# Building neighbour lists and a matvec row block by row block beside loading, in a graph-layer kernel

**Profile.** One profiled execution on the slowest core, in us unless ns is written; L12 is line 12 of the kernel. 1 busy time (PEld: TensorE's weight loads), 2 busy tenths in 40 slices (PEclk: granted clock), 3 DMA queues, 4 the chain that ended last, 5 costly groups with the idle time before them and its releaser, 6 DMA issues.

```text
span 549.9 us, 13907 instructions
## 1 busy us (share of the span) xinstructions
PE 413.3 (75%) x5444; PEld 282.9 (51%) x5444; DVE 364.3 (66%) x820; ACT 155.7 (28%) x272; POOL 260.1 (47%) x304
## 2 busy tenths in 40 slices
PE   0864645665868489998989999898989924895991
PEld 0863644554867334444445444454544513794891
DVE  0664765667978816668677676766867785458747
ACT  5484666572557311011111110111110000111112
POOL 1515655565005236777776776777776441000000
PEclk9866565556555689999989999999998975698796
DMA  7979999866003449888987888898987400000001
GB/s 272 285 258 319 330 318 281 296 251 219 4 4 110 157 159 342 322 342 314 348 329 292 299 316 301 337 340 312 344 334 251 162 14 6 7 4 2 2 4 39
DMA packets 34486, 118.60 MB, mean 216 GB/s; under 512 B 13008, under 2 KB 19280, under 8 KB 21456
## 3 DMA queue, kind: packets, MB, share of 16 engines
q0 software_dynamic: 13312, 61.75, 30.4%
q1 hardware_dynamic: 21120, 56.04, 30.3%
HBM read 110.56 MB, written 18.87 MB: 235 GB/s over the span
## 4 chain that ended last, share of the span: by engine, by line
DMA 21%; PE 21%; DVE 20%; issue 15%; POOL 10%; ACT 9%; SPq 3%; POOLq 1%; DVEq 1%; ACTq 0%
DMA slots<-adj 7%; PE bank L1082 6%; PE bank L1084 5%; PE bank L1083 5%; DMA gathered<-xw,gather_idx 5%; DMA listed_f<-adjT,picks 4%; POOL slots L469 4%; POOL gathered L483 4%; DVE slots L695 3%; DMA row<-adj 3%; POOL listed_f L460 3%; ACT slots L537 2%; DVE row L814 2%; ACT row L576 2%; DMA r_pairs<-slots 2%
## 5 line engine op out<-in xcount | busy, mean ns | idle before, releaser
L1096 PE MATMUL bank<-ident,slots 128*128 128x128 f16 x512 | 55.9, 298 | 58.8 <-ACT slots L537 53.1
L1082 PE MATMUL bank<-slots,listed 128*128 128x512 f16 x256 | 97.0, 379 | 0.0
L1083 PE MATMUL bank<-slots,listed 128*128 128x512 f16 x256 | 97.0, 379 | 0.0
L1084 PE MATMUL bank<-slots,listed 128*128 128x512 f16 x256 | 97.0, 379 | 0.0
L1096 PEld LDWEIGHTS bank<-ident,slots 128*128 128x128 f16 x512 | 48.8, 139 | 63.2 <-ACT slots L537 42.2
L469 POOL DMA_INDIRECT slots<-r_pairs,picks x64 | 64.7, 1010 | 32.4 <-issue 19.3
L460 POOL DMA_INDIRECT listed_f<-adjT,picks x64 | 62.8, 981 | 20.7 <-issue 15.5
L483 POOL DMA_INDIRECT gathered<-xw,gather_idx x60 | 57.3, 955 | 25.0 <-issue 14.0
L591 ACT ACTIVATE listed<-listed_f,t_scaled 128x128 f16<-128x128 f32 x64 | 25.0, 400 | 110.1 <-DMA listed_f<-adjT,picks 102.7
L849 DVE SCALAR_TENSOR_TENSOR listed<-listed_f,t_scaled,listed 128x128 f16<-128x128 f32 x64 | 21.5, 351 | 48.1 <-ACT listed L591 46.6
L1082 PE MATMUL bank<-slots,at 128*128 128x64 f16 x512 | 51.3, 199 | 2.6 <-DVE slots L998 2.6
(11 more groups left out here) (193 smaller groups left out, 955.4 us busy)
## 6 DMA issues: line engine op xcount, KB each, us to landing
r_pairs<-slots SPq DMA_DIRECT2D x16, 1024.0 KB, 9.5
slots<-r_pairs SPq DMA_DIRECT2D x16, 1024.0 KB
slots<-adj SPq DMA_DIRECT2D x10, 1024.0 KB, 8.7
row<-adj SPq DMA_DIRECT2D x6, 1024.0 KB, 7.1
listed_f<-adjT SPq DMA_DIRECT2D x16, 64.0 KB, 10.2
own_pairs<-listed SPq DMA_DIRECT2D x16, 64.0 KB, 9.2
own_l<-own_pairs SPq DMA_DIRECT2D x16, 64.0 KB
listed_f<-adjT,picks POOLq DMA_INDIRECT x64
```

The source lines that it names most:

```text
L1082: nc.tensor.matmul(acc, lhs_hi, rhs_hi, start=start, stop=False, skip_group_check=skip)
L1083: nc.tensor.matmul(acc, lhs_hi, rhs_lo, start=False, stop=False, skip_group_check=skip)
L1084: return nc.tensor.matmul(acc, lhs_lo, rhs_hi, start=False, stop=stop, skip_group_check=skip)
L1096: ins = nc.tensor.transpose(banks[t][:, :].bitcast(F16)[:, bass.ts(k, P)], nat[u][:, part, bass.ts(h * KB // 2 + k, P)], ident16[:, :])
```

**Timings so far.**

| what | value |
|---|---|
| measured, median of 3 | 553.81 us |
| profiled execution: its own time / its span | 551.81 us / 549.9 us |
| busy in the span: PE, DVE, ACT, POOL | 413.3, 364.3, 155.7, 260.1 us |
| 50 to 80 us: PE, DVE, ACT, POOL busy; DMA share | 15.78, 18.65, 21.55, 16.94 us; 0.98 |
| 80 to 110 us: the same | 16.68, 17.92, 18.09, 16.33 us; 0.90 |
| 145 to 160 us: the same | 10.72, 11.74, 8.35, 0.00 us; 0.01 |
| 160 to 175 us: the same | 12.29, 14.73, 9.61, 4.63 us; 0.09 |
| granted TensorE clock, 50 to 80 / 145 to 175 / 205 to 220 us | 0.56 / 0.50 / 1.00 |

**Computes.**

```python
def _laplacian(A):
    d = jnp.sum(A, axis=-1); dinv = 1.0 / jnp.sqrt(d)
    return A * dinv[:, None] * dinv[None, :]
S = _laplacian(A)
S = I + t[0] * S + t[1] * (S @ S)         # t = sigmoid(theta)
S = _laplacian(S)                         # needs the row sums of S
mask = rank_of(-S in its row) < 4         # the four largest of each row
x = ((S * mask) @ x) @ W.T + b
...
Ax = A @ x                                # later layers: products with A
```

**Change tried.** The flags are kept in groups of four row blocks, each group in one of two PSUM banks in turn. From round 5 of the loading on, each round also makes the two one-hots of the block five behind it, and TensorE turns them into lists one round later; 22 of the 32 steps are placed so. Each block's entry of the first vector is computed as its row sum comes (`inverse_root` on ScalarE, `entry_pair` on GpSimd), and the first matvec is summed up in PSUM over the rounds, two blocks behind (`first_matvec`). The one-hots move from the memory of `row`, which the loads use, to that of `x1`. The steps done by ScalarE are n % 4 == 3 in place of n % 4 == 1. The last ten list steps run inside the second matvec, and the first unit's split (`split_listed`) comes ahead of that matvec's result on VectorE.

```diff
-        EARLY = 10
+        FIRST = 4
+        GC = FIRST * KB
+        GROUP_BANKS = [banks[4], banks[5]]
+        FLAGS, POS, COUNTS = [[bank[:, at0:at0 + GC] for bank in GROUP_BANKS] for at0 in (0, P, 2 * P)]
+        LISTS = [banks[7][:, 0:KB * KB // 2], banks[4][:, 3 * P:3 * P + KB * KB // 2]]
+        BEHIND = FIRST + 1
+        EARLY = KB - BEHIND
-        sum_out = g_bc[:, N // 2:N].bitcast(F16)
+        sum_out = at[:, HI, :, bass.ts(KB - 1, P)]
-        lower = row[:, 0:lower_w].bitcast(F16).rearrange("p (h k c) -> p h k c", h=3, c=P)
+        onehot_mem = x1_mem[:, :, :].rearrange("p a b -> p (a b)")
+        lower = onehot_mem[:, 0:lower_w].bitcast(F16).rearrange("p (h k c) -> p h k c", h=3, c=P)
         def by_act(n):
-            return n % 4 == 1
+            return n % 4 == 3
 # GpSimd
+            def entry_pair(r):
+                pool.wait_ge(entry_ready, r + 1)
+                col = slice(r, r + 1)
+                step.link(nc.gpsimd.tensor_copy(vec16[:, r, HI:HI + 1], vec[:, col]))
+                nc.gpsimd.tensor_tensor(vec16[:, r, LO:LO + 1], vec[:, col], vec16[:, r, HI:HI + 1], ALU.subtract) \
+                    .then_inc(block_ready, 1)
             for r in range(KB):
+                entry_pair(r)
                 own_lhs(r)
 # ScalarE
+            def inverse_root(r):
+                nc.scalar.activation(vec[:, r:r + 1], c_row[:, r:r + 1], ACT.Sqrt, scale=V_SCALE * V_SCALE / R_SCALE) \
+                    .then_inc(entry_ready, 1)
             for r in range(KB):
                 if r + 1 < KB:
                     row_sums(r + 1)
                 split_hi(r)
+                inverse_root(r)
                 if r >= 1:
                     evacuate(r - 1, 2)
+                if r >= BEHIND and by_act(2 * (r - BEHIND) + 1):
+                    onehots(2 * (r - BEHIND) + 1)
 # VectorE
+            def flag_group(q):
+                ...
+                dve.wait_ge(flags_ready, q + 1)
+                link(nc.vector.tensor_scalar(flags16[:, cols], FLAGS[q % 2], 0.0, None, ALU.is_gt))
+                link(nc.vector.memset(flags16[:, own:own + (FIRST - 1) * (KB + 1) + 1:KB + 1], 0.0))
+                nc.vector.tensor_scalar(pos_f[:, cols], flags16[:, cols], -FAR, FAR, ALU.mult, ALU.add) \
+                    .then_inc(tables_ready, 1)
+            def place_group(q):
+                ...
+                dve.wait_ge(pos_ready, q + 1)
+                ...                                # eight small operations on 128 x 64
+                nc.vector.tensor_scalar(pos, lower16[:, cols], -1.0, None, ALU.mult).then_inc(places_ready, 1)
             for r in range(KB):
                 if r >= 1:
                     evacuate(r - 1, 3)
                 if r + 1 < KB:
                     inverse_sums(r + 1)
                 split_lo(r)
                 evacuate(r, 0)
                 evacuate(r, 1)
+                if r >= FIRST and r % FIRST == 0:
+                    flag_group(r // FIRST - 1)
+                if r >= BEHIND and r % FIRST == 1:
+                    place_group(r // FIRST - 1)
+                if r >= BEHIND:
+                    onehots(2 * (r - BEHIND))
+                    onehots(2 * (r - BEHIND) + 1)
+                if r == KB // 2 + BEHIND + 1:
+                    evacuate_lists(0)
             evacuate(KB - 1, 3)
...
+            flag_group(NG - 1)
+            place_group(NG - 1)
+            count_units()
             matvec_out(0)
             split_vec()
-            for n in range(EARLY, KB + EARLY):
+            for n in range(2 * EARLY, 2 * KB):
                 onehots(n)
-                if n == KB + 2:
-                    evacuate_lists(0)
+            evacuate_lists(1)
+            for b in range(UNIT):
+                split_listed(0, b)
             matvec_out(1)
             split_vec()
-            for n in range(KB + EARLY, 2 * KB):
-                onehots(n)
-            evacuate_lists(1)
-            for b in range(UNIT):
-                split_listed(0, b)
 # TensorE
+            def first_matvec(m):
+                ...
+                for t in range(4):
+                    pe.wait_ge(tp_evac[t], m + 1)
+                pe.wait_ge(block_ready, m + 1)
+                for k, i in [(k, m) for k in range(m + 1)] + [(m, i) for i in range(m)]:
+                    ...                            # the two matmuls of a block, as before
             def row_block(r):
                     if t == 1:
+                        if r >= BEHIND and r % FIRST == 1:
+                            positions(q - 1)
+                        if r > BEHIND:
+                            list_step(2 * (r - BEHIND - 1))
+                            list_step(2 * (r - BEHIND - 1) + 1)
+                        if r >= 2:
+                            first_matvec(r - 2)
-            positions()
-            matvec(0)
-            matvec(1)
+            positions(NG - 1)
+            for m in (KB - 2, KB - 1):
+                first_matvec(m)
+            mark_matvec()
+            for n in range(2 * EARLY - 2, 2 * EARLY):
+                list_step(n)
+            second_matvec()                        # list steps 22 to 31 inside it
             for q in range(CH):
                 spread_g(q)
-            for n in range(KB + EARLY, 2 * KB):
-                list_step(n)
```

More of the change, by code:

```diff
@@ L198, in graph_layers @@
         lower_w, upper_w = 3 * HALF * P // 2, 2 * KB * KB // 2
-        lower = row[:, 0:lower_w].bitcast(F16).rearrange("p (h k c) -> p h k c", h=3, c=P)
-        upper = row[:, lower_w:lower_w + upper_w].bitcast(F16).rearrange("p (h k c) -> p h k c", h=2, c=KB)
+        onehot_mem = x1_mem[:, :, :].rearrange("p a b -> p (a b)")
+        lower = onehot_mem[:, 0:lower_w].bitcast(F16).rearrange("p (h k c) -> p h k c", h=3, c=P)
+        upper = onehot_mem[:, lower_w:lower_w + upper_w].bitcast(F16).rearrange("p (h k c) -> p h k c", h=2, c=KB)
         at_tab = [NT]
@@ L240, in graph_layers @@
         sum_ready = sem("sum_ready")
+        entry_ready = sem("entry_ready")
+        block_ready = sem("block_ready")
         own_ready = sem("own_ready")
@@ L526, in row_sums @@
                     act.wait_ge(r_stored[0], 16)
-                nc.scalar.activation(sum_out if r > DEPTH else nat[u][:, HI, :], rows[u], ACT.Copy,
-                                     accum_out=deg[:, r:r + 1]).then_inc(sum_ready, 1)
+                if r > DEPTH:
+                    junk, src = sum_out, rows[u].rearrange("p (k c) -> p k c", c=P)
+                else:
+                    junk, src = nat[u][:, HI, :], rows[u]
+                nc.scalar.activation(junk, src, ACT.Copy, accum_out=deg[:, r:r + 1]).then_inc(sum_ready, 1)
             def split_hi(r):
@@ L544, in evacuate, with onehots @@
                                banks[t][:, :].bitcast(F16).rearrange("p (k c) -> p k c", c=P)).then_inc(tp_evac[t], 1)
+            act_steps = [0]
+            def onehots(n):
+                act.wait_ge(places_ready, n // (2 * FIRST) + 1)
+                act.wait_ge(onehot_used, n - 2)
+                for k in range(HALF):
+                    nc.scalar.activation(lower[:, n % 3, k, :], iota16, ACT.Square,
+                                         bias=pos_f[:, n * HALF + k:n * HALF + k + 1]).then_inc(act_step, 1)
+                act_steps[0] += HALF
+                act.wait_ge(act_step, act_steps[0])
+                nc.scalar.activation(lower[:, n % 3], lower[:, n % 3], ACT.Relu, bias=one_s[:, 0:1], scale=-1.0) \
+                    .then_inc(onehot_act, 1)
+            def inverse_root(r):
+                nc.scalar.activation(vec[:, r:r + 1], c_row[:, r:r + 1], ACT.Sqrt, scale=V_SCALE * V_SCALE / R_SCALE) \
+                    .then_inc(entry_ready, 1)
             row_sums(0)
@@ L561, in _ @@
             nc.scalar.activation(droot[:, :], deg[:, :], ACT.Sqrt).then_inc(root_out, 1)
+            for n in range(2 * EARLY, 2 * KB):
+                if by_act(n):
+                    onehots(n)
             more = unit_count(act)
             units, total = more + 1, more * KB + KB
[L566 to L581, removed]
             def split_listed(v, b):
@@ L712, in _ @@
[L712 to L745, removed]
@@ L748, in _ @@
[L748 to L768, removed]
@@ L770, in _ @@
[L770 to L776, removed]
@@ new lines, in count_units @@
+            def count_units():
+                link(nc.vector.tensor_reduce(red[:, 0:1], u_s[:, :], AX.X, ALU.max))
+                link(nc.vector.tensor_scalar(red[:, 1:2], red[:, 0:1], float(UNIT * SLOT), None, ALU.is_gt))
+                for n in range(2, MOST_UNITS):
+                    link(nc.vector.tensor_scalar(red[:, 2:3], red[:, 0:1], float(UNIT * SLOT * n), None, ALU.is_gt))
+                    link(nc.vector.tensor_tensor(red[:, 1:2], red[:, 1:2], red[:, 2:3], ALU.add))
+                nc.vector.tensor_copy(more_units[:, :], red[:, 1:2]).then_inc(units_ready, 1)
@@ L789, in evacuate_lists @@
```

(155 more changed lines are left out.)

51 lines of the change are left out of this document (24 added, 27 removed).

**Outcome.** Faster: a run takes 2.6% less time than it did.

The changed kernel takes 537.39 us (median of 4 runs, 534.63 to 538.97) beside 551.9 us for the kernel before in the same series (median of 4, the three runs told of ahead and one more; 549.36 to 555.07). The ratio is 0.9742, with a 95% interval of 0.9696 to 0.9788: faster by 2.6%, or 14.5 us. The profiled execution took 534.63 us, its span is 532.9 us.

A forecast was written before the change was run, and what follows sets the result against it. VectorE was to replace the DMA engines as the limit of loading. Loading 12 us longer, the middle stage 24 us shorter and 4 us off the second unit's gather sum to -16 us: 538 us, range 524 to 554.

The forecast's parts named there:

- The middle stage: From the end of the last split to the first product: 43 us left in place of 67.3, 24 us less.
- the vector for the second matvec: After the last split: two one-hots, the last group and the unit count take about 14 us.
- that matvec with the ten list steps: In the middle stage, the second matvec with ten list steps takes 17 us.
- Lists and first split: In the middle stage, lists and the first unit's split take 4 us.
- root, spread and g copies: At the end of the middle stage, the root, spread and g copies take 8 us.
- Loading: Last eleven loading rounds: VectorE work 8.1 us, 8.6 with waits, replaces DMA as limit; loading ends about 12 us later.
- The gather of the second unit: Among the products: lists ready about 8 us ahead instead of 1.5, so the 4.51 us wait mostly goes, saving 4 us.
- The strongest way to the other side: Loading: inserted work not absorbed, eleven rounds cost 3.5 us or more each, 38 us, kernel 564 us; slower by over 1%: 0.12.

**Why the prediction was right, and the steps that missed.**

**The main cause.** The kernel is 14.5 us faster (537.39 us beside 551.9, ratio 0.9742) because the middle stage, from the end of the last split of a row block (a VectorE instruction) to the first product, fell from 67.3 to 44.3 us, while loading grew by only 10.5 us, from 126.8 to 137.3. Most of the lists' one-hot work and nearly all of the first matvec now run while the rows are still being loaded, and about two thirds of VectorE's part of it (20.0 of 30.4 us) went into time in which VectorE had waited. In the order that the instructions have, both halves of the change are needed. With the lists put back behind the loading the kernel took 0.9973 of the time of before, and with the first matvec put back 0.9974; neither can be told from no gain. The reason is that the two kinds of work ran beside each other in the middle stage. With the lists back VectorE was busy 41.50 of 45 us there and TensorE waited for it. With the matvec back VectorE waited 15.22 us for TensorE. That wait is also one of order: VectorE's last ten one-hot steps stand behind it in its program, and no kernel was run with them ahead of it, so how much the lists alone could gain is not shown.

**The middle stage: right in size, by two errors that nearly cancel.** The forecast was 43 us for what is left after the last split, and 44.3 were measured. Up to the vector for the second matvec it said 14 us; 11.3 passed (137.3 to 148.6). For that matvec with the ten list steps it said 17; 21.3 passed, to the last list step at 169.9 us. The difference is as large as three gaps of TensorE inside that matvec, 4.3 us in all, in which it waited for no other engine that the profile shows:

```profile
158.12 0.16 PE L1221 MATMUL bank<-vec,at 128*128 128x1 f16 x1 [1.55 <-issue]
163.83 0.19 PE L1219 MATMUL bank<-vec,at 128*128 128x2 f16 x1 [2.19 <-issue]
167.90 0.16 PE L1219 MATMUL bank<-vec,at 128*128 128x2 f16 x1 [0.55 <-issue]
```

For a one-hot TensorE waited 0.20 us there, ahead of the last list step; ScalarE's last one-hot ends at 169.3 us, so without the gaps that one-hot might have held the stage instead. The matvecs of the kernel before have one gap of this kind, of 0.21 us. The forecast took every matmul at 27 ns and had no term for gaps. What stops TensorE in them is not shown. The change also moved the first unit's gathers into this stretch, issued from 148.70 to 160.5 us. With the first matvec put back behind the loading, the gathers ran during that matvec, and the gaps (4.1 us) were there, with none in the second. Gathers alone do not make such a gap: in the kernel before they were issued beside its second matvec, from 170.88 to 182.2 us, and none followed there. Lists and first split were 3.5 us beside 4, root, spread and g copies 8.2 beside 8. That errors of 3 and 4 us, of opposite sign, leave 1.3 us is luck.

**Loading: right in size, and VectorE is the engine nearest its limit, though it had room.** The forecast let VectorE's 3.5 us of new work per round lengthen each of eleven rounds by about 1.1 us, 12 us in all. The rounds grew from 7.09 to 8.14 us, and the end of the last split moved by 10.5 us. Inside the round the forecast counted 8.1 us of VectorE work and 0.5 of waits. Measured from the split of round 5 to the last are 7.57 busy and 0.57 idle, beside 4.53 and 2.57 before, and the round before was taken as 7.45, from the two splits of one round. So new work of 3.0 us per round made it 1.05 us longer. VectorE was 0.93 busy in these rounds, not full: 0.65 us more of VectorE work per round moved the end of the last split by 3.1 us, and the same again by a further 6.4 us. The idle time between those splits went from 5.7 us to 2.0 with the first addition and stayed at 2.2 with the second, which is why the first was half absorbed and the second was not. With 0.99 us more per round on ScalarE the end did not move (137.2 us). With the first matvec taken out it moved by 0.7 us, as much as two executions of the same loading differ by. So VectorE is the engine nearest its limit, and the one-hots make most of the cost: without them the split ended at 130.0 us. The rest, from 126.8 to 130.0 us, was not taken apart, and no run changed the bytes that are loaded, so a part of the transfers in the pace is not excluded.

**The gather of the second unit: wrong.** The forecast took 4 us off because the second half of the lists would be ready earlier and the 4.51 us gather on the chain would go. It did not go; the chain still shows it with 4.57 us. The step that failed was reading a piece of the chain as a wait that TensorE sits through. TensorE's rows around it, in the kernel before and then in the changed one (idle before the instruction in brackets), show that it does not:

```profile
208.95 0.39 PE L1082 MATMUL bank<-slots,own_l 128*128 128x512 f16 x1 [0.37 <-DVE row L880]
```

```profile
195.18 0.39 PE L1125 MATMUL bank<-slots,own_l 128*128 128x512 f16 x1 [0.50 <-DVE row L923]
```

TensorE was at work on the first row's products nearly all that time and stood idle for 0.37 and 0.50 us. From start to start, the first product of the second row came 0.87 us after the one ahead of it in the changed kernel, where products otherwise follow by 0.22, so 0.65 us could be won. Nor was the order of the lists what held the gather: GpSimd issues it behind a gather of stored rows that waits for the first unit's own products, in both kernels. With all these gathers issued ahead, the second row of products started 0.66 us earlier, not 4. In the sum the mistake is hidden by luck, since the stages after the first product came out 4.5 us shorter in the profiled execution. Of that, 1.2 us are the first row of products (13.60 us in place of 14.83), and the rest is within what those stages differ by, 351.3 to 355.8 us, among kernels that do the same there.

**The strongest way to the other side** was that no new work is absorbed and each round costs 3.5 us more. It did not happen: a round grew by 1.05 us. ScalarE sums and scales the next block while VectorE makes one-hots, so less is left of VectorE's wait for ScalarE ahead of a split. In the kernel before VectorE waited ahead of 8 of the last 10 splits, 11.9 us in all; in the changed kernel it waited ahead of 3 of them, 3.6 us in all.

**What to carry to other kernels.**

Work moved into a stage with idle engines costs what is left over once the fullest engine's idle time is used: count busy time per round for each engine over whole rounds, and expect a part of the last idle time to be used too (here from 5.7 to 2.0 us of ten rounds, and no further). When two engines' work runs side by side in the stage that is to be shortened, moving only one of them can give almost nothing, as both halves did here with the rest of the program left in its order; look at what would be left as the limit before judging half a change. A transfer on the chain that ended last is worth only the idle time of the engine behind it, so read that engine's own idle before taking the transfer's length off the sum.

**What the runs showed of the hardware.**

GpSimd's subtraction on 128 x 1 elements has a median of 0.19 us over its 16 instances. One that began while VectorE's split ran took 2.17 us, and it ended with the split. GpSimd's timeline, then VectorE's, of the changed kernel:

```profile
113.14 0.19 POOL L442 TENSOR_TENSOR vec<-vec 128x1 f16<-128x1 f32 x1
...
127.83 2.17 POOL L442 TENSOR_TENSOR vec<-vec 128x1 f16<-128x1 f32 x1
```

```profile
127.61 2.34 DVE L726 SCALAR_TENSOR_TENSOR slots<-slots,c_row 128x2048 f16<-128x2048 f32 x1
```

127.83 + 2.17 is 130.00, and the split ends at 129.95. The Trainium skill, SBUF — State Buffer, under "SBUF: two separate sides", says that VectorE and GpSimd share a pair of ports under an exclusive lock, and that a VectorE instruction with two inputs in SBUF takes it for its whole length against a GpSimd instruction that reads SBUF. The trace agrees, with the 2.17 us: here both instructions read SBUF. These instructions are not on the chain that ended last.

The granted clock was 0.50 through the matvecs in both kernels, half of 2.4 GHz, and reached 1.00 after the spread, in which TensorE was nearly always busy (2.84 of 3 us before, 3.32 of 4 after). In the kernel before, list steps with little for TensorE to do came next (0.34 us busy of 3, then 0.90 of 4), the clock fell to 0.51, and the first row of products began at 0.64 (194 to 198 us). In the changed kernel the products follow the spread and began at 1.00 (182 to 186 us). That fits the 14.83 and 13.60 us that the first row took. In the two chains a product of 512 columns follows the last by 0.43 us at the lower level and by 0.22 us at the higher. The Trainium skill, TensorE: Matmul & The Clock Gate, under "Wait — 56ns, not 53.3ns?", gives 426.7 and 215.7 ns from start to start at 1.2 and 2.4 GHz; the trace agrees. The nearness of the spread alone doesn't settle it: in the kernel in which VectorE makes one of its copies from PSUM twice per round, the products followed the spread as closely (TensorE idle 1.61 us between them in both kernels), and the first of them took 0.59 us instead of 0.38.
